# Stores of batch 0's second head pair ahead of a wait for rows of ones, and two of its rotary tiles on GpSimd

### What does this kernel compute?

```python
x = x + 0.5 * ffn(layernorm(x), ...)          # 8 experts, capacity 512 each
x = x + attn(layernorm(x), ...)
x = x + 0.5 * ffn(layernorm(x), ...)

def attn(x, wq, wk, wv, wproj, g_rms):
    q, k, v = (x @ wq.T), (x @ wk.T), (x @ wv.T)      # heads of 16
    q, k = rms(q), rms(k)                             # g_rms * t * rsqrt(mean(t*t) + eps)
    q, k = rope(q), rope(k)                           # u1*cos + u2*sin, -u1*sin + u2*cos
    attn = softmax(q @ k.T / 4 + 1.0)
    return (attn @ v) @ wproj.T
```

### What does the change do?

SP's eight stores of the second head pair (pieces 0 to 3) now come ahead of the wait for ScalarE's rows of ones; only the load into QF stays behind that wait. In `lead`, GpSimd rotates tiles 3 and 7 of heads 0 to 7, with T31 as its scratch, before its copies `wide_of`; VectorE rotates the other six, sums the squares of tile 7 with only tiles 0, 1, 2 and 4 rotated, and waits for GpSimd (`lead_pool`) before it scales tiles 3 and 7. TensorE's wait on the same semaphore goes from 2 to 4.

```diff
@@ sync_program, lead
-                e.wait_ge(set_act, 2)
                 for _ in stores(0, 0, 4):
                     pass
+                e.wait_ge(set_act, 2)
                 for i in range(2):
                     e.wait_ge(st_q[i], 64)
                 load_pair(e, QF[0], 0, PIECE_Q, 1, ld_u[0])
@@ tensor_program, lead
                     if hf:
-                        e.wait_ge(lead_pool, 2)
+                        e.wait_ge(lead_pool, 4)
@@ vector_program, lead
                 turned(2)
-                summed(3, 0)
-                turned(3)
-                for t in range(4, 8):
+                for t in range(3, 8):
                     summed(t, 0)
-                    next(root[0])
-                    if t < 6:
-                        turned(t, root[0])
+                    if t > 3:
+                        next(root[0])
+                    if t == 4:
+                        turned(4, root[0])
                 next(root[1])
+                turned(5, root[0], root[1])
                 turned(6, root[0], root[1])
                 next(root[0], None)
                 next(root[1])
-                turned(7, root[1])
                 e.wait_ge(rq_root, 1)
                 for t in range(4):
+                    if t == 3:
+                        e.wait_ge(lead_pool, 1)
                     scale_half(e, t, 0)
                     next(root[1])
...
                 for t in range(4, 8):
+                    if t == 7:
+                        e.wait_ge(lead_pool, 2)
                     scale_half(e, t, 0)
@@ gpsimd_program, lead
+                for t in (3, 7):
+                    turn_begun(e, own, t, 0, T31[:, t // 4, :])
+                    own.wait(e)
+                    turn_ended(e, own, t, 0, T31[:, t // 4, :], lead_pool)
                 for t in range(6, 8):
                     e.wait_ge(rope_out[1], t - 3)
                     e.tensor_copy(wide_of(t), pair_of(t)).then_inc(lead_pool, 1)
```

### What did one profiled run look like?

How to read it: one execution, slowest core, us unless ns; L and a number is a source line. 1 busy time by engine, 2 the same in 40 slices (tenths; PEclk the granted TensorE clock), 3 DMA queues, 4 the chain that set the end, 5 groups by cost and what they waited for, 6 DMA issues and landing times.

```text
span 2210.7 us, 36342 instructions
## 1 busy us (share of the span) xinstructions
PE 2116.0 (96%) x13015; PEld 1080.5 (49%) x13015; DVE 1744.2 (79%) x2570; ACT 1671.5 (76%) x3251; POOL 978.1 (44%) x1213
## 2 busy tenths in 40 slices
PE   5799999999999999999999999999999999998997
PEld 4589873434444344344434434343444333345897
DVE  7777677888879888988888798888888898626674
ACT  5666645788887888888788888888887887854664
POOL 5786426653651672265148316723650101104442
PEclk9899996999999999999999999999999999999999
DMA  7454415244344343434443434443353335113331
GB/s 251 152 191 137 151 32 111 58 98 94 69 100 83 78 100 84 84 69 107 79 90 75 105 63 78 100 93 64 61 119 61 73 64 116 35 29 103 138 117 66
DMA packets 137843, 208.72 MB, mean 94 GB/s; under 512 B 30527, under 2 KB 95295, under 8 KB 137408
## 3 DMA queue, kind: packets, MB, share of 16 engines
q1 hardware_dynamic: 129792, 189.14, 36.5%
q0 software_dynamic: 7680, 16.87, 2.2%
q10 hardware_dynamic: 192, 0.39, 0.1%
HBM read 128.87 MB, written 72.01 MB: 91 GB/s over the span
## 4 chain that ended last, share of the span: by engine, by line
PE 71%; DVE 9%; ACT 3%; issue 1%; DMA 1%; SPq 0%; POOL 0%; POOLq 0%; ACTq 0%; DVEq 0%
PE PS L1125 20%; PE PS L1109 19%; PE PS L1092 11%; PE PS L999 6%; DVE NMX L2319 5%; PE PS L1063 3%; PE PS L806 2%; PE PS L961 1%; PE PS L963 1%; PE PS L962 1%; PE PS L941 1%; PE PS L943 1%; PE PS L942 1%; PE PS L1132 1%; ACT PB L1524 1%
## 5 line engine op out<-in xcount | busy, mean ns | idle before, releaser
L2319 DVE TENSOR_REDUCE NMX<-PS 128x1 f32<-128x1024 f32 x1024 | 1222.0, 1219 | 232.0 <-PE PS L1092 226.9
L1524 ACT ACTIVATE PB<-PS 128x512 f32<-128x512 f32 x2048 | 1098.5, 605 | 205.1 <-PE PS L1109 194.7
L1109 PE MATMUL PS<-QF,KF 51*128 51x512 f32 x2048 | 789.9, 461 | 6.0 <-ACT PB L1524 2.6
L1092 PE MATMUL PS<-KF,QF 49*128 49x512 f32 x2048 | 706.3, 444 | 19.1 <-DVE NMX L2319 15.9
L1109 PEld LDWEIGHTS PS<-QF,KF 51*128 51x128 f32 x2048 | 324.1, 184 | 551.7 <-ACT PB L1524 315.7
L1125 PE MATMUL PS<-PB,V 128*17 128x512 f32 x4096 | 539.0, 598 | 0.1
L1092 PEld LDWEIGHTS PS<-KF,QF 49*128 49x128 f32 x2048 | 312.3, 187 | 150.8 <-DVE NMX L2319 97.1
L1965 DVE TENSOR_TENSOR HLR<-HL,HHR 128x512 fp32r<-128x512 f32 x128 | 92.4, 723 | 85.7 <-ACT HHR L1450 85.7
L2690 POOL TENSOR_TENSOR R1R<-R,HI 128x512 fp32r<-128x512 f32 x62 | 79.3, 1279 | 168.0 <-ACT R L1487 168.0
L961 PE MATMUL PS<-W2H,HLR 128*128 128x256 f32 x512 | 143.0, 279 | 0.0
L963 PE MATMUL PS<-W2H,HHR 128*128 128x256 f32 x512 | 141.7, 277 | 0.0
(11 more groups left out here) (346 smaller groups left out, 3104.2 us busy)
## 6 DMA issues: line engine op xcount, KB each, us to landing
W<-in_w SPq DMA_DIRECT2D x32, 1024.0 KB, 8.0
QF<-qs SPq DMA_DIRECT2D x186, 128.0 KB, 4.4
KF<-qs SPq DMA_DIRECT2D x186, 128.0 KB, 7.2
qs<-HI SPq DMA_DIRECT2D x64, 256.0 KB, 2.2
qs<-R1R SPq DMA_DIRECT2D x62, 256.0 KB, 2.5
QX<-x2d SPq DMA_DIRECT2D x8, 1024.0 KB, 5.4
out_x<-QX SPq DMA_DIRECT2D x8, 1024.0 KB, 4.9
YT<-YU SPq DMA_DIRECT2D x124, 64.0 KB, 3.9
```

Source lines behind the costliest of these rows:

```text
L1092: m = e.matmul(PS[:, 2 * i + half, :], QF[k][at:at + ROWS_S, p * SEQ + ti * 128:p * SEQ + ti * 128 + 128], KF[k][at:at + ROWS_S, p * SEQ + ...
L1109: e.matmul(PS[:, bank, :], KF[k][at:at + ROWS_ST, p * SEQ + sbk * 128:p * SEQ + sbk * 128 + 128], QF[k][at:at + ROWS_ST, p * SEQ + th * 51 ...
L1524: e.activation(PB[j % 3][:, h * 512:(h + 1) * 512], PS[:, place["e", tile], :], ACT.Exp).then_inc(e_out, 1)
L2319: e.tensor_reduce(NMX[:, u % 2, at:at + 1], PS[:, 2 * i:2 * i + 2, :], AX.XY, ALU.max, negate=True).then_inc(s_max, 1)
```

### What were the times without the change?

| what | value |
|---|---|
| time, median of three runs | 2214.59 us |
| the profiled execution: its own time, span | 2212.55 us, 2210.7 us |
| busy: PE, DVE, ACT, POOL | 96%, 79%, 76%, 44% |
| chain that ended last: PE, DVE, ACT | 71%, 9%, 3% |

### What happened to the run time?

The edit hardly moved the run time (-0.38%).

The kernel after takes 2205.43 us (median of five runs, 2203.66 to 2206.95) against 2214.59 us before (2213.81 to 2216.21): 9.2 us less by the medians. The ratio from all runs is 0.9962 with a 95% interval of 0.9951 to 0.9974, which is 8.4 us (5.8 to 10.9). The forecast was 2212.0 us, within a range of 2206.0 to 2215.2 us, and most likely no difference above 0.2%. The profiled execution took 2206.95 us, with a span of 2205.2 us. It is the slowest of its five, and that of before (2212.55 us) lies under its median, so the two traces differ by 5.5 us of span and not by 9.2.

A forecast was written before the change was run, and what follows sets the result against it. VectorE was taken to bound the stretch up to step 0, QF's loads step 8, and TensorE the rest. Gains of 0.6 + 2.0 = 2.6 us gave 2214.6 - 2.6 = 2212.0 us, range 2206.0 to 2215.2 us.

The forecast's parts named there:

- The stores go out as the parts come, and the loads move up by about 6 us: SP near the start: without the wait the last store goes out near 340 instead of near 346 us, loads following.
- The spare time forecast behind step 8's loads, some 3 us: Ahead of step 8: loads about 6 us earlier, needed only 2.6 us earlier with the first gain, leave some 3 us.
- Step 8 needs them only 2.02 us earlier, so the stall's 2.0 us are the gain: TensorE's wait ahead of step 8 for QF's second pair: the whole stall goes, giving 2.0 us.
- GpSimd takes two turns, and step 0 comes 0.6 us earlier: VectorE's chain up to step 0: sum of tile 7's squares at most 0.95 us earlier, step 0 about 0.6 us.
- two small steps of the root: VectorE, formerly ahead of the sum of tile 7's squares, now behind it: they give back about 0.3 us.
- The clock may add some microseconds, and I don't count on it: TensorE's clock of 0.50 near step 8: full speed sooner would return some microseconds more; left out of the sum.
- The same clock the other way ends near 2217 us: Clock falls some steps earlier or returns later, about 1 us a step, eating the 2.6 us; slower by over 0.2%: 0.07.
- The saving carries through to the end: Behind step 8 TensorE is the limit up to the end, so the 2.6 us should carry through.

### Why the prediction came out too small

The main cause of the gain is the place of the eight stores. Before, they waited for ScalarE's rows of ones, and that dated step 8: its loads into QF landed so late that it could not start earlier, however soon TensorE was ready. With the stores moved alone the kernel took 2205.8 us against 2213.6 us; with GpSimd's two turns alone 2213.2 us against 2213.6 us, which is no difference (ratio 1.0007, 0.9995 to 1.0018). Where the stores wait for the rows of ones, step 8 starts 27.1 to 27.5 us behind step 0 in all three traces; where they don't, it starts 21.6 to 23.4 us behind it in all four, without a wait. With the whole change a second comparison gave 2206.6 us against 2213.0 us. The forecast had the right mechanism for this stall, and mis-sized what its removal is worth.

Point by point:

- **The stores go out as the parts come, and the loads move up by about 6 us.** Right. Reckoned from the start of ScalarE's operation that squares tile 7, the first store moved from 342.26 - 318.34 = 23.92 to 15.90 us and QF's loads from 30.83 to 24.49 us, 6.3 us earlier. The spare time forecast behind step 8's loads, some 3 us, shrank, as step 8 itself came sooner: reckoned from step 0 the loads are issued at 12.60 instead of 19.40 us, so with the same time to land they would be there about 27.26 - 6.80 = 20.5 us behind step 0, by this estimate 1.2 us ahead of the 21.62 us at which step 8 starts.
- **Step 8 needs them only 2.02 us earlier, so the stall's 2.0 us are the gain.** This is the term that was mis-sized, and the main step that failed. 2.02 us is what was left after TensorE had gone through steps 4 to 7 at half speed, which the trace of before shows as 6.00 busy us of 6 at a clock of 0.50. Those steps had a date to wait for, so their slowness cost nothing, and the whole slack was larger. With the turns alone and the stores left where they were, TensorE was at full clock there, was through step 7 at 351.64 - 329.94 = 21.7 us behind step 0, and stood still for 5.77 us. With 14 products of ones less in front of step 8, the wait was 4.36 us, step 8 stayed where it was, and the time did not change (ratio 0.9996). Once the date is gone the term is 27.26 - 21.62 = 5.6 us at full clock, and 3.9 us where the clock falls in those steps (23.35 us from step 0 to step 8).
- **GpSimd takes two turns, and step 0 comes 0.6 us earlier.** Wrong in sign, and the second step that failed: the time that VectorE loses beside a working GpSimd stood in the sum with nothing. From tile 7's square to step 0 it was 11.43 us before and 11.89 us after, 0.5 us longer. The forecast was 0.95 us for an earlier sum of tile 7's squares, less about 0.3 us for two small steps of the root that move behind it. The second term was right: two more of them, at 0.13 to 0.14 us apiece from start to start, stand there (0.27 us). The sum itself came only 0.61 us earlier (0.94 us behind the start of the square instead of 1.55 us), since a root step of 0.22 us took 0.67 us beside GpSimd's turn of tile 7. Behind the sum two more operations were stretched by the same turn, from 0.19 to 0.45 us and from 0.28 to 0.83 us, so that the first scaling came 4.85 us behind the sum instead of 3.77. The account closes: 0.61 - 0.27 - 0.81 = -0.47 us. GpSimd's turn of tile 3 stretches VectorE more, but comes ahead of tile 7's squares: where GpSimd turned tile 3 only, a multiplication of 0.42 us took 0.73 us beside it and an addition of 0.43 us took 0.91 us.

  The page "SBUF — State Buffer" of the Trainium skill, in "SBUF: two separate sides", says that a VectorE operation with two SBUF inputs and a GpSimd operation that reads SBUF share a port pair that one of them holds for its whole instruction, while the other fully blocks. The four stretched operations of a turn are of this kind, and the sums, with one input, kept their 0.41 us: so far the trace agrees. But VectorE's four operations and GpSimd's four, which take 1.43 us with GpSimd idle and 2.37 us in GpSimd's later turns, together 3.80 us, were through in 2.90 us (315.15 to 318.05 us), so one did not stop outright for all of the other's time, as far as the rough spans of GpSimd tell. One operation with a single input took 0.45 us instead of 0.19 in the trace of after. In the same section the Trainium skill's page counts VectorE operations in a 2-port perf mode among those that take the pair; no run here shows whether this one was in such a mode.
- **The clock may add some microseconds, and I don't count on it.** The direction was right, and the argument fell short. TensorE stays slow through stretches without a stall, true, but the point was what the slow clock costs before and after the change: nothing ahead of a dated step, and all of it behind one that isn't dated.
- **The same clock the other way ends near 2217 us.** It did not come in the median. Single runs did come near it: three of ten with the stores alone took 2213.7 to 2217.9 us, and two of seven with the whole change 2212.9 us.
- **The saving carries through to the end.** It does in the medians. In single executions it is blurred: from step 16, where the first maxima are transposed, to the end the seven traces have 1822.1 to 1826.4 us, in no clear order. The trace of after is 5.5 us shorter than that of before: 5.6 us less from step 0 to step 8 and 3.2 us less from there to step 16, but step 0 stands 2.0 us later, mostly for reasons ahead of the change, and the rest is 1.3 us longer.

The sum as it should have stood is 5.6 us for the date at full clock, less 0.5 us for the turns: 5.1 us, and 5.6 us for the stores alone. Measured were 9.2 us by the medians and 8.4 us (5.8 to 10.9) by the ratio, in a second comparison 6.4 us and 4.2 us (0.9 to 7.7), and with the stores alone 7.8 us and 5.5 us (1.5 to 9.3). So the sum lies within two of the three intervals and 0.7 us under the third. What lies above it could come from steps 8 to 16, which took 27.0 to 30.5 us in the four traces with the stores moved (clock 0.66 to 0.88) and 27.6 to 31.5 us in the three without (0.59 to 0.82). The means differ by 1.7 us, but the ranges overlap. That the earlier loads shorten the half speed there is therefore not shown; it was not tried by a run of its own and stays open.

### What carries over to other kernels?

The stall that a trace shows ahead of a step that waits for a transfer need not be all that its removal brings. Here 2.02 us were seen and 3.9 to 5.6 us came back up to that step: what TensorE had lost before it to a slow clock was free as long as the date stood. So measure the distance from the last free event to the step that waits, and ask how soon the engine could be there at its best speed. And before work goes from VectorE to an idle GpSimd, look at what VectorE does in the same microseconds: if both read two SBUF operands, the move can cost about what it saves (here 1.34 us lost for 1.20 us saved).

### What did the runs show of the hardware?

- TensorE's clock fell to 1.2 GHz and rose again at other places in each execution, though the instructions on TensorE were the same: in the kernel before from 342 to 383 us, after from 360 to 374 us, and in a second trace of after from 341 to 348 and again near 365 to 371 us. Being busy did not bring it back: from 344 to 350 us of the trace of before TensorE was busy for 6.00 of 6.00 us at 0.50. The page "TensorE: Matmul & The Clock Gate" of the Trainium skill, in "Part 1: The HAM clock gate", says that throttled is the default state and that activity releases it. This case agrees only in part, as those 6 us show. With the turns alone the clock fell near 353.8 us, after TensorE had stood still since 351.6, and was back near 367.4 us, after TensorE had been at work again since 357.4 with short waits. In the traces of before and after the return came when 128-row transpositions had joined the products, from 379.2 and 373.4 us on; with the turns alone, and near 348 us in the second trace of after, it came without any, so they are not what it takes. What sets the place of the fall and the return stays open.
- One turn beside one turn: VectorE's four operations 2.72 us instead of 1.43 us in summed durations, GpSimd's four 2.61 us instead of the 2.37 us of its turns later in the kernel before.
- Ten runs of one kernel spread from 2204.4 to 2217.9 us with the stores alone, and sixteen of the kernel before from 2208.3 to 2218.4 us, so a change of 5 us is seen only over several runs.
